# An attention and mixture-of-experts layer on one core: routing by pairwise ranks, an earlier place for three ScalarE instructions, and two matmul groups of attention swapped

**Profile.** The page is one execution under the profiler, slowest core; times in us unless marked ns, Lnnn a source line. Parts: engine busy times, 40 slices in busy tenths (PEclk is TensorE's granted clock), DMA queues, the critical chain, the costliest instruction groups (busy, mean ns, idle before and its releaser), DMA issues.

```text
span 903.4 us, 14559 instructions
## 1 busy us (share of the span) xinstructions
PE 872.3 (97%) x4822; PEld 478.2 (53%) x4822; DVE 618.7 (68%) x969; ACT 445.5 (49%) x726; POOL 627.6 (69%) x368
## 2 busy tenths in 40 slices
PE   5989999999999998999999999999999999998998
PEld 4667888888888766333333333333333333332687
DVE  6877565555554686687777787777777777871775
ACT  3742332223222322676767676666666666666200
POOL 7830789235540000899999999999999999999600
PEclk9999999999999999999999999999999999999999
DMA  9999432334621210322121212221523332100572
GB/s 336 320 283 327 160 122 66 119 116 133 148 100 53 62 34 27 86 60 66 36 77 48 78 36 66 60 66 36 144 75 90 93 94 78 42 25 30 146 226 78
DMA packets 128936, 95.70 MB, mean 106 GB/s; under 512 B 33184, under 2 KB 119456, under 8 KB 128864
## 3 DMA queue, kind: packets, MB, share of 16 engines
q1 hardware_dynamic: 120480, 75.82, 28.4%
q0 software_dynamic: 4736, 14.68, 4.9%
q10 hardware_dynamic: 3648, 4.27, 1.3%
HBM read 55.03 MB, written 39.71 MB: 105 GB/s over the span
## 4 chain that ended last, share of the span: by engine, by line
PE 78%; POOL 8%; issue 5%; DVE 2%; ACT 1%; POOLq 0%; DVEq 0%
PE ps_cm L1271 22%; PE ps_f L1126 12%; PE ps_f L1147 10%; PE ps_s L1259 9%; PE ps_f L1250 6%; PE ps_s L1126 4%; POOL big L548 4%; POOL big L553 4%; PE ps_f L1322 3%; PE ps_s L1322 3%; PE ps_cm L1222 3%; PE ps_f L1133 2%; PE ps_cm L1214 2%; PE ps_s L1108 1%; PE ps_cm L1229 1%
## 5 line engine op out<-in xcount | busy, mean ns | idle before, releaser
L951 DVE TENSOR_REDUCE mpart<-ps_f 128x2 f32<-128x1024 f32 x240 | 286.6, 1210 | 104.8 <-PE ps_f L1250 104.7
L708 ACT ACTIVATE big<-ps_s 128x1024 f32<-128x1024 f32 x256 | 261.9, 1023 | 123.0 <-PE ps_s L1259 115.8
L548 POOL TENSOR_TENSOR big<-big 128x1024 f32<-128x1024 f32 x128 | 299.1, 2369 | 0.5
L1271 PE MATMUL ps_cm<-big,mid 128*64 128x512 f32 x1024 | 276.2, 617 | 0.5 <-ACT r_eq L683 0.4
L553 POOL TENSOR_TENSOR big<-big 128x1024 f32<-128x1024 f32 x64 | 150.4, 2362 | 101.5 <-ACT big L708 101.5
L1259 PE MATMUL ps_s<-QT_r,KT_r 64*128 64x512 f32 x512 | 124.2, 482 | 2.1 <-ACT big L708 0.9
L1259 PEld LDWEIGHTS ps_s<-QT_r,KT_r 64*128 64x128 f32 x512 | 47.7, 183 | 146.0 <-ACT big L708 125.8
L1250 PE MATMUL ps_f<-KT_r,QT_r 64*128 64x512 f32 x480 | 98.0, 405 | 0.0
L1271 PEld LDWEIGHTS ps_cm<-big,mid 128*64 128x64 f32 x1024 | 50.7, 134 | 88.8 <-issue 87.8
L1126 PE MATMUL ps_f<-big_r,xT_hi 128*128 x232 | 76.6, 411 | 0.0
L1147 PE MATMUL ps_f<-big_r,wrk_r 128*128 x312 | 61.2, 294 | 6.6 <-DVE w_in_r L809 2.0
(11 more groups left out here) (160 smaller groups left out, 1271.3 us busy)
## 6 DMA issues: line engine op xcount, KB each, us to landing
qd<-big SPq DMA_DIRECT2D x16, 512.0 KB, 4.1
mid<-qd SPq DMA_DIRECT2D x32, 256.0 KB, 2.9
cd<-big SPq DMA_DIRECT2D x32, 256.0 KB, 2.1
big<-cd SPq DMA_DIRECT2D x14, 512.0 KB, 5.3
r_gt<-xd SPq DMA_DIRECT2D x39, 128.0 KB, 2.0
yd<-wrk SPq DMA_DIRECT2D x39, 128.0 KB, 1.7
big<-L_ffn_expert_gate_up SPq DMA_DIRECT2D x4, 1024.0 KB, 9.7
big<-L_ffn_expert_gate_up POOLq DMA_DIRECT2D x4, 1024.0 KB, 6.1
```

Of the source, the lines that this page charges most:

```text
L548: nc.gpsimd.tensor_tensor(o, o, probs[:, kt, :, :], ALU.add).then_inc(t_add, 1)
L708: nc.scalar.activation(probs[:, kt, :, :], ps_s[:, :].rearrange("p (h q) -> p h q", h=2), ACT.Exp, scale=SCALE).then_inc(t_e, 1)
L951: V.tensor_reduce(mpart[:, v % 2, 4 * qt:4 * qt + 4].rearrange("p (e k) -> p e k", k=2)[:, :, kc], ps_f[kc][:, :].rearrange("p (e k) -> p ...
L1271: last = mm(ps_ctx[e * DV:(e + 1) * DV, :], v_nat[:, lu // 4 % 2, kt, :], probs[:, kt, e, :], start=kt == 0, stop=kt == 7)
```

**Starting point.**

| What | Value |
|---|---|
| Time, median of 3 (lowest to highest) | 904.44 us (903.31 to 905.23) |
| Profiled execution: time, span | 905.23 us, 903.4 us |
| Granted TensorE clock, mean | 0.998 |
| PE busy | 872.3 us (97%) |
| DVE busy | 618.7 us (68%) |
| POOL busy | 627.6 us (69%) |
| ACT busy | 445.5 us (49%) |
| PE idle until DVE wrote `hidT_lo` (L809) | 3.8 us in 6 waits, longest 1.6 us |
| Chain that ended last | PE 78%, POOL 8%, issue 5%, DVE 2%, ACT 1% |

**Reference program.**

```python
xn = layernorm(x)                                  # over 256
qkv = xn @ W_attn                                  # 16 query heads and 4 key heads of 16, 4 value heads of 64
q, k = rope(q), rope(k)
probs = softmax(q @ k.T / 4)                       # 1024 x 1024 for each head and batch
attn = (probs @ v).reshape(2, 1024, 1024) @ W_out + b_out
base = (silu(xn @ bg) * (xn @ bu)) @ base_down     # 256 -> 512 -> 256, every token
w, idx = top_k(softmax(xn @ gate_w), 2)            # 8 experts, lowest index wins a tie
w = w / w.sum(-1)
moe = sum over the two chosen experts e of w_e * (silu(xn @ g_e) * (xn @ u_e)) @ d_e
out = x + attn + moe + base
```

**Patch.** There are three parts. The top-2 choice, which took a maximum, marked it, and repeated that on the rest (12 instructions of at most 128 elements for each partition), compares every pair of logits instead (five instructions of 1,024 input elements), counts for each expert how many beat it, and reads the two choices off the counts. Its three pieces stand behind base steps 0, 1 and 2 in place of 0 and 1, so that all later pieces of the routing, and TensorE's counting matmuls, stand one step later. On ScalarE, the square root for tiles 4 to 7 and the issue of the two base weight loads stand ahead of the copies of the first two transposed tiles. In attention, `weighted` of key tile 7 of the unit before stands behind `fill_pair` instead of ahead of it.

```diff
--- before.py
+++ after.py
@@ -44,7 +44,7 @@
 C_ID, C_TRI, C_COS, C_SIN = 0, 128, 256, 384
 C_TIE = 512
-C_THR = C_TIE + E
+C_THR = C_TIE + E * E
 C_TIX = C_THR + NT
 C_ALL = C_TIX + XTILES
@@ -85,7 +85,7 @@
         tri = cst[:, C_TRI:C_TRI + P]
         cosT = cst[:, C_COS:C_COS + TB * DK].rearrange("p (t d) -> p t d", d=DK)
         sinT = cst[:, C_SIN:C_SIN + TB * DK].rearrange("p (t d) -> p t d", d=DK)
-        order = cst[:, C_TIE:C_TIE + E]
+        tie = cst[:, C_TIE:C_TIE + E * E].rearrange("p (e f) -> p e f", f=E)
 
@@ -576,7 +576,12 @@
             act.dma_start(w_in[:, :, QK_COLS + NKV * DV:], gate_w.rearrange("(k p) n -> p k n", p=P)).then_inc(s_win, 16)
             std_of(0, 2)
             std_of(2, 2)
-
+            std_of(4, 4)
+
+            act.dma_start(base_gu_raw[:, GU:].rearrange("p (k n) -> p k n", k=KC),
+                          base_gu.rearrange("(k p) n -> p k n", p=P)).then_inc(s_wbase, 16)
+            act.dma_start(base_dn_raw[:, DN:].rearrange("p (k n) -> p k n", k=IC),
+                          base_dn.rearrange("(k p) n -> p k n", p=P)).then_inc(s_wbase, 16)
             act.sem_inc(a_vg, 2)
             act.sem_inc(a_ro, 2)
@@ -606,11 +611,6 @@
             for t in range(2):
                 a_xT_out(t, t)
-            std_of(4, 4)
-            act.dma_start(base_gu_raw[:, GU:].rearrange("p (k n) -> p k n", k=KC),
-                          base_gu.rearrange("(k p) n -> p k n", p=P)).then_inc(s_wbase, 16)
-            act.dma_start(base_dn_raw[:, DN:].rearrange("p (k n) -> p k n", k=IC),
-                          base_dn.rearrange("(k p) n -> p k n", p=P)).then_inc(s_wbase, 16)
             for t in range(NT):
                 a_vg_out(t, t % 2)
                 if t + 2 < NT:
@@ -825,29 +825,31 @@
             dve.wait_ge(a_vev, NT)
             dve.wait_ge(s_mem, 6)
             V = nc.vector
-            full = [P, NT, E]
+            full = [P, NT, E, E]
             pre = bank[7][:, 0:NT * E].rearrange("p (t e) -> p t e", e=E)
             tot = bank[7][:, NT * E:2 * NT * E].rearrange("p (t e) -> p t e", e=E)
             c_end, x_end = 0, 1
-            first_of = order.unsqueeze(1).to_broadcast(full)
-            rest = r_eq[:, 0:NT * E].rearrange("p (t e) -> p t e", e=E)
-
-            def route_choose(s, logits):
-
-                link(V.tensor_reduce(best[:, s, :], logits, AX.X, ALU.max))
-                link(V.tensor_tensor(tmp[:, :, :], logits, best[:, s, :].unsqueeze(2).to_broadcast(full), ALU.is_equal))
-                link(V.tensor_tensor(tmp[:, :, :], tmp[:, :, :], first_of, ALU.mult))
-                link(V.tensor_reduce(rank[:, :, 0], tmp[:, :, :], AX.X, ALU.max))
-                link(V.tensor_tensor(sel[:, s, :, :], tmp[:, :, :], rank[:, :, 0:1].to_broadcast(full), ALU.is_equal))
-
-            def route_first():
-
-                route_choose(0, lg[:, :, :])
-                link(V.scalar_tensor_tensor(rest, sel[:, 0, :, :], -3.0e38, lg[:, :, :], ALU.mult, ALU.add))
-
-            def route_second():
-
-                route_choose(1, rest)
+            gt4 = r_gt[:, :].rearrange("p (t e f) -> p t e f", e=E, f=E)
+            eq4 = r_eq[:, :].rearrange("p (t e f) -> p t e f", e=E, f=E)
+            l_f = lg[:, :, :].unsqueeze(2).to_broadcast(full)
+            l_e = lg[:, :, :].unsqueeze(3).to_broadcast(full)
+            def route_rank():
+
+                link(V.tensor_tensor(gt4, l_f, l_e, ALU.is_gt))
+                link(V.tensor_tensor(eq4, l_f, l_e, ALU.is_equal))
+                link(V.tensor_tensor(eq4, eq4, tie.unsqueeze(1).to_broadcast(full), ALU.mult))
+
+            def route_rank2():
+
+                link(V.tensor_tensor(r_gt[:, :], r_gt[:, :], r_eq[:, :], ALU.add))
+                link(V.tensor_reduce(rank[:, :, :], gt4, AX.X, ALU.add))
+
+            def route_select():
+
+                for s in range(2):
+                    link(V.tensor_scalar(sel[:, s, :, :], rank[:, :, :], float(s), None, ALU.is_equal))
+                    link(V.tensor_tensor(tmp[:, :, :], sel[:, s, :, :], lg[:, :, :], ALU.mult))
+                    link(V.tensor_reduce(best[:, s, :], tmp[:, :, :], AX.X, ALU.add))
                 V.tensor_tensor(sel[:, 2, :, :], sel[:, 0, :, :], sel[:, 1, :, :], ALU.add).then_inc(r_sel, 1)
                 V.tensor_tensor(wts[:, 0, :], best[:, 1, :], best[:, 0, :], ALU.subtract).then_inc(r_d, 1)
@@ -913,8 +915,8 @@
                     V.tensor_copy(pos[:, s, :], posf[:, s, :]).then_inc(r_pos, 1)
 
-            between = [[route_first], [route_second], [], [route_counts], [route_tiles, route_slots], [route_positions],
-                       [route_experts]]
+            between = [[route_rank], [route_rank2], [route_select], [], [route_counts], [route_tiles, route_slots],
+                       [route_positions], [route_experts]]
             low_xT(0, 0)
             for n, parts in enumerate(between):
                 gate_silu(n, n % 2)
@@ -1179,7 +1181,7 @@
             pe.wait_ge(a_vev, NT)
             x_T(1, 1, None)
             up(1, 1, 0, BASE)
-            for n in range(1, 3):
+            for n in range(1, 4):
                 step(n, n % 2, None, base, BASE, base)
             pe.wait_ge(r_sel, 1)
@@ -1187,7 +1189,7 @@
             sflat = sel[:, 2, :, :].rearrange("p t e -> p (t e)")
             mm(bank[7][:, 0:NT * E], tri, sflat, start=True, stop=True)
             mm(bank[7][:, NT * E:2 * NT * E], ones[:, :], sflat, start=True, stop=True).then_inc(r_cnt, 1)
-            for n in range(3, NT - 1):
+            for n in range(4, NT - 1):
                 step(n, n % 2, None, base, BASE, base)
             pe.wait_ge(r_tab, 3)
@@ -1299,12 +1301,12 @@
             for lu in range(UNITS):
                 for kt in range(8):
                     scores(lu, kt)
-                    if kt == 0 and lu:
-                        weighted(lu - 1, 7)
                     if lu + 2 < UNITS:
                         fill_pair(lu + 2, kt)
                     if kt:
                         weighted(lu, kt - 1)
+                    elif lu:
+                        weighted(lu - 1, 7)
                     for name in misc_of(lu, kt):
                         misc(lu, name)
             weighted(UNITS - 1, 7)
@@ -1338,7 +1340,7 @@
     c[:, C_COS:C_COS + TB * DK] = tiles(np.concatenate([cos, cos], 1))
     c[:, C_SIN:C_SIN + TB * DK] = tiles(np.concatenate([-sin, sin], 1))
-    c[:, C_TIE:C_TIE + E] = E - np.arange(E)
+    c[:, C_TIE:C_TIE + E * E] = (np.arange(E)[None, :] < np.arange(E)[:, None]).astype(np.float32).reshape(-1)
     c[:, C_THR:C_THR + NT] = P * np.arange(NT)
     c[:, C_THR] = -1
     c[:, C_TIX:C_TIX + XTILES] = np.arange(XTILES)
```

**Effect.** The edit cost 1.7% of the run time.

The changed kernel takes 919.24 us (median; 918.92 to 919.85), the kernel before 903.99 us (903.31 to 905.23) beside it: 15.25 us more, a ratio of 1.0174 with a 95% interval of 1.0162 to 1.0187. It is 1.7% slower, clear of the noise.

What follows compares the result with a forecast made beforehand. TensorE, busy 97% of the span, was taken to carry most of the chain of waits. 904.4 + 2.5 + 2.5 + 3.9 + 3 gave 916 us, stated as 915 us, 8 in 10 between 909 and 920.

Steps and rivals of the forecast that it cites:

- the four places of loss: Start, routing, scatter and attention, forecast at +2.5, +2.5, +3.9 and about +3 us; slower overall had chance 0.92.
- The start: ScalarE's first copy waits behind square root and two issues; first projection 3.7 us later, GpSimd gives back about 1: +2.5 us.
- The routing: Base steps 0 to 2: larger VectorE operations delay the low part that TensorE waits for: +2.5 us.
- The scatter: Positions come one base step (4.85 us) later, about 1 us of slack before the reload's first tile; TensorE stops: +3.9 us.
- Attention: Last weighted group ends 0.23 us later, context copy late; TensorE waits 0.12 us in each of 30 units: about +3 us.
- The order of the groups in itself: In attention, the swapped matmul groups were said to cost TensorE the same in either order.
- the terms would partly hide each other: Across the whole kernel, the four delays may partly overlap, so 915 us was said instead of the 916 us sum.

**Why the prediction was right, and where it was short.**

The direction, the range (909 to 920 us) and the four places of loss were right; the likeliest time, 915 us, was 4.2 us too low. The time rose by 15.25 us, from 903.99 to 919.24 us, and no single part is the cause. Four separate delays in front of TensorE, which was busy for 97% of the span before, add up nearly in full. The largest, 5.0 us, is ScalarE's copy of the context, which in each of 29 attention units ends too late for TensorE's next matmul. The third column is read between points of the trace; up to attention, the reference is a run whose clock stayed at full speed there, of the kernel with only attention's two matmul groups swapped, which is the kernel before up to that point.

| Delay | Forecast | In the changed kernel | With that part alone |
|---|---|---|---|
| ScalarE's first copies behind a square root and two transfer issues | 2.5 us | 4.2 us | 908.12 us against 904.02 us |
| Pairwise choice on VectorE | 2.5 us | 2.1 us | 907.08 us against 904.02 us |
| Positions and scatter one base step later | 3.9 us | 4.6 us | 908.92 us against 904.02 us |
| Context copy late for the next weighted group | 3 us | 5.0 us | 909.54 us against 904.02 us |

The third column is made from ScalarE's gate activations: step 0 at 58.49 instead of 54.32 us; 80.64 instead of 78.54 us from there to step 15; 9.72 instead of 5.15 us from step 15 to 16; and 474.52 instead of 469.52 us from the first to the last context copy. Their sum is 15.84 us, against 15.25 us between the medians. The first row is the least certain: executions of the same program reach step 0 up to 1 us apart (54.32 to 55.34 us in five profiles with the old start, 58.49 to 59.19 us in three with the new one), and the means are 4.1 us apart.

**The start: right mechanism, mis-sized.** The forecast let GpSimd give back about 1 us of a late start of 3.7 us and put the rest at 2.5 us. It gave back nothing. The first copy began 3.5 us late (13.73 instead of 10.24 us): 2.1 us until the end of the square root, which waits for VectorE's variances, and 1.4 us for the two issues, a split read from the trace and not tested. GpSimd scaled its last pair of tiles from 39.69 us instead of 35.60 us, 4.1 us later: its work is chained to the projected tiles, so it was delayed with them, and new idle time stood in front of it (4.21 us ahead of the first low part). With the three ScalarE instructions moved alone the kernel took 4.1 us more.

**The routing: right in its sum, with one piece mis-sized.** The forecast gave the three pieces behind steps 0, 1 and 2 about 1.0, 0.4 and 1.1 us. ScalarE's gate activations show the next step 1.2, 0.6 and 0.2 us longer: the eight small instructions of the third piece cost next to nothing. An instruction on 1,024 elements took 1.21 to 1.23 us and one on 128 elements 0.29 us. TensorE's idle time behind the low parts rose from 3.8 to 6.2 us, and the forecast was 2.5 us in all. The Trainium skill, in VectorE: DVE Perf Modes, section "The TRN2 errata — SBUF-src ops pay a fixed extra latency per instruction", gives (N + 151)/0.96 ns for a float32 `tensor_tensor` add; the estimates from it, 1.22 us for N = 1024 and 0.29 us for N = 128, agree with the trace. So eight times the elements cost 4.2 times the time, and five large instructions with seven on 128 elements are still dearer than twelve on 128 elements: VectorE was busy 5.5 us longer (624.2 instead of 618.7 us).

**The scatter: right mechanism, short by what followed the stall.** GpSimd's 32 scatters take 41 us at a pace of about 1.3 us each, before and after, so positions that come a base step later bring the first sorted tile a step later. The forecast took 4.85 us less a slack of about 1 us, 3.9 us. TensorE stood 3.3 us, as the slack was nearer 1.6 us: from the issue of the reload to the first use took 3.66 us with only attention's swap (130.84 to 134.50 us) and 2.04 us where TensorE waited for it (142.15 to 144.19 us). What the forecast lacked is the clock. In the windows behind the stall the granted clock was 0.50 (1.2 GHz) from 144 to 147 us and 1.00 (2.4 GHz) again from 148 us; pairs of matmuls that take 0.40 us took 0.63 us, and the group of twelve took 2.71 us (144.53 to 147.24 us) where it took 1.48 us (134.93 to 136.41 us) with only attention's swap: 1.2 us more. The same wait and the same fall stand in the kernel whose only change is the later place, which took 908.92 us against 904.02 us.

**Attention: right mechanism, mis-sized twice.** The forecast let the copy of the context end at 619.35 us for a matmul due at 619.30 us, which left 0.07 us from the copy's end to TensorE's start: 0.12 us of gap for each unit. The start of the copy was right (1.25 us behind the exponential's start, 1.24 us forecast), but TensorE started 0.14 us after its end (631.51 and 631.65 us), so the gap is 0.2 us, in a unit period that grew by 0.21 us. In the kernel before the slack was 0.17 us (619.13 and 619.30 us), of which that hand-over left 0.03 us. The forecast also let GpSimd's work hide a part and took 3 us for 30 times 0.12 us. With the two matmul groups swapped alone the time between the first and the last context copy grew by 5.1 us, so GpSimd hid nothing; only the last three intervals between copies, together 42.34 instead of 43.21 us, gave 0.9 us back. Halving the copy's columns took the gap away and 4.0 us off the time (919.24 to 915.25 us); in the kernel before it changed nothing (904.52 and 903.7 us). So the gap is the copy's and not the order's.

**The order of the groups in itself is free, as forecast.** Between weighted groups, a lone group of two 64-row matmuls takes 0.42 us and three in a row take 0.89 us, as in the kernel before (616.98 to 617.40 and 618.41 to 619.30 us); two in a row take 0.66 or 0.67 us where TensorE does not wait, and the changed order has two such pairs. That is 1.31 us in the old order and about 1.32 us in the new. So a group of that kind advances the chain by about 0.43 us behind a group of another tile shape and by 0.23 us behind one of the same shape. The Trainium skill says in TensorEngine Tiling (Array Packing), section "Key Properties", that a change of the tiling mode drains the engine; the 0.20 us between the two cases is in line with it.

**That the terms would partly hide each other was not borne out.** The forecast went from its sum of 916 us down to 915 us by it. The terms come one after another on TensorE, and their sizes in the changed kernel (4.2, 2.1, 4.6 and 5.0 us) are those of the parts alone by the same points of the trace (4.1, 3.0, 4.75 and 5.1 us) but for one: the choice alone costs about 1 us more, since there TensorE's counting matmuls wait 1.1 us for it, and the later place takes that wait away.

**What to carry to other kernels.**

Where one engine is busy nearly all the time, look for each change at which producer hands over last to it, and at the slack of that hand-over in hundredths of a microsecond: a copy that was ready 0.17 us ahead had only 0.03 us to spare, and 0.2 us in each of some 29 units was the largest loss of the change. Moving the start of a long fixed-pace sequence later (here 32 scatters in 41 us) costs time beyond its slack, here 1.6 us, even where it adds no instruction. A stall of the busiest engine can cost more than its length, as here 3.3 us of waiting became 4.6 us.

**What was not expected of the hardware.**

- Behind the 3.3 us stall the granted clock fell to 0.50 for about 3 us and cost another 1.2 us in the changed kernel. It fell likewise in the kernel in which only the routing's later pieces were moved.
- The same fall came in two of the eight profiled executions at the start of the base steps, where TensorE idles 2.1 us in all eight for the low part of the first tile. The profiled execution of the kernel before had a clock of 0.55 and 0.60 from 54 to 58 us, that of the kernel with only the routing's later pieces moved 0.76 and 0.50, and that of the changed kernel 1.00 throughout. From step 0 to step 15 the kernel before took 79.94 us in it, against 78.54 us in a run of the kernel that differs from it only in attention's swap: 1.4 us more, most of the 1.6 us by which its attention starts later (374.59 and 372.95 us). The two spans differ by 14.1 us and the medians by 15.25 us mainly for this reason.
- A gap of 0.2 us on TensorE, repeated in 29 units, is in no row of its waits: those list 0.4 us for the copy, in 2 places, before and after. ScalarE's waits for the last weighted group show it from the other side, with 1.2 us in one place before and 7.7 us in 30 places after.
